# Graph attention on eight cores: weights in whole rows, bulk loads issued by ScalarE, new order of G and statistics

### What is the reference?

```python
h = jnp.maximum(_layernorm(x, axis=-1), 0.0)        # x: 4096 x 512
q = h @ W_q.T + b_q
k = h @ W_k.T + b_k
v = h @ W_v.T + b_v
z = (q @ k.T) / sqrt(512)
s = where(z * adj == 0, -10000, z * adj)            # adj: 4096 x 4096 of 0 and 1
out = x + relu(softmax(s, axis=1) @ v)
```

### What does the change do?

The two weight matrices and the two biases lie side by side in one tensor of rows of 1026 floats, and each of the four chunks is one transfer with its own semaphore; x quad 1 (tiles 4 to 7) stays with SyncE behind chunk 3. The other loads of x, the adjacency, Wv and bv are issued by ScalarE, in between its own instructions, in place of SyncE. The products of G are ordered by high and low part of M. VectorE takes the low parts of M before the statistics of tile 7, and the statistics of tiles 8 to 15 earlier; ScalarE takes `rectify` of tiles 5 to 7 between the parts of G.

```diff
-W_COLS = DIM + 1
-W_PARTS = (slice(0, 1), slice(1, 2), slice(2, KC))
+W_COLS = 2 * DIM + 2
@@ SyncE
-            def load_w(i):
-                es = W_PARTS[i]
-                for w, rows in enumerate((wk_rows, wq_rows)):
-                    sp.dma_start(w_all[:, es, w, :], rows.rearrange("(e p) d -> p e d", p=P)[:, es, :]).then_inc(w_loaded[i], 16)
+            def load_w(e):
+                sp.dma_start(w_all[:, e, :], w_rows[e]).then_inc(w_loaded[e], 16)
@@
             load_first_x(0)
             load_first_x(1)
             load_w(2)
-            load_x(1)
+            load_w(3)
+            sp.dma_start(h_all[:, QUAD:2 * QUAD, :], x_quads[1]).then_inc(x_loaded[1], 16)
             turn_h(0)
             turn_h(2)
-            load_adj(0)
-            load_x(2)
-            load_adj(1)
-            load_x(3)
             turn_h(4)
             turn_h(6)
-            load_adj(2)
-            load_adj(3)
-            load_x(4)
             turn_p(0)
-            load_adj(4)
             turn_p(1)
-            load_x(5)
             turn_h(8)
             turn_h(10)
-            load_adj(5)
@@ TensorE
-            def project_g(half, c, ks):
-                for k in ks:
-                    if half == 0:
-                        pe.wait_ge(m_hi_ready, k + 1)
-                        pe.wait_ge(m_lo_ready, k + 1)
-                    for m, (a, b) in enumerate(HI_LO):
...
+            def project_g_high(half, c):
+                for k in range(KC):
+                    if half == 0:
+                        pe.wait_ge(m_hi_ready, k + 1)
+                    for b in (HI, LO):
...
+            def project_g_low(half, c):
+                for k in range(KC):
+                    if half == 0:
+                        pe.wait_ge(m_lo_ready, k + 1)
...
+            product_m(KC - 1, 3)
             pe.wait_ge(u_part_ready, KC)
             pe.matmul(u_bank[:, :], ones[:, :], u_part[:, :], start=True, stop=True).then_inc(u_row_ready, 1)
-            product_m(KC - 1, 3)
...
-            project_g(0, 0, range(KC - 1))
-            project_g(0, 2, range(KC - 1))
-            project_g(0, 0, range(KC - 1, KC))
-            project_g(0, 1, range(KC))
-            project_g(0, 2, range(KC - 1, KC))
-            project_g(0, 3, range(KC))
+            project_g_high(0, 0)
+            project_g_high(0, 2)
+            project_g_low(0, 0)
+            project_g_high(0, 1)
+            project_g_low(0, 1)
+            project_g_low(0, 2)
+            project_g_high(0, 3)
+            project_g_low(0, 3)
@@ ScalarE
             copy_row()
+            load_x(2)
+            load_adj(0)
             act.wait_ge(scale_ready, 1)
             for k in range(KC):
                 high_m(k)
-            for t in range(QUAD, 2 * QUAD):
-                rectify(t)
+            rectify(4)
             act.wait_ge(g_shift_ready, 1)
-            for c in range(KC):
-                high_g(0, c)
+            high_g(0, 0)
+            high_g(0, 1)
+            rectify(5)
+            high_g(0, 2)
+            high_g(0, 3)
+            rectify(6)
+            rectify(7)
             for t in range(QUAD, 2 * QUAD):
                 high_h(t)
+            load_x(3)
+            load_adj(1)
             for c in range(KC):
                 high_g(1, c)
-            for t in range(8, 10):
+            load_adj(2)
+            for t in range(8, 11):
                 rectify(t)
                 high_h(t)
+            load_adj(3)
             exp(0)
             high_p(0)
+            load_x(4)
             exp(1)
             high_p(1)
+            load_adj(4)
...
+                if n + 2 < UNITS:
+                    load_adj(n + 2)
+                if n in (QT, QT + 1):
+                    load_x(n + 2)
@@ VectorE
-            row_stats(4)
-            row_stats(5)
             add_u(3)
...
+            row_stats(4)
...
+            for k in range(KC):
+                low_m(k)
             row_stats(7)
-            low_m(0)
             moments(1)
-            for k in range(1, KC):
-                low_m(k)
...
-            for c in range(KC):
-                low_g(0, c)
+            low_g(0, 0)
+            low_g(0, 1)
+            row_stats(8)
+            low_g(0, 2)
+            low_g(0, 3)
+            row_stats(9)
             dot_u(2)
             dot_u(3)
             for t in range(QUAD, 2 * QUAD):
                 low_h(t)
+            row_stats(10)
+            row_stats(11)
+            moments(2)
...
-            row_stats(8)
             evacuate(0, 0)
-            row_stats(9)
-            row_stats(10)
+            row_stats(12)
             evacuate(1, 0)
-            row_stats(11)
-            moments(2)
-            for c in range(KC):
-                low_g(1, c)
+            row_stats(13)
+            low_g(1, 0)
+            low_g(1, 1)
+            row_stats(14)
+            low_g(1, 2)
+            low_g(1, 3)
+            row_stats(15)
+            moments(3)
```

More of the change, by code:

```diff
@@ L63, with adj_preln_attention @@
 WV_AT = 12
-def adj_preln_attention(nc, x, adj_t, wk_rows, wq_rows, wv_t, bv, out):
+def adj_preln_attention(nc, x, adj_t, w_rows, wv_t, bv, out):
     ctx = ExitStack()
@@ L138, in adj_preln_attention @@
         hT = h_turned[:, 0:2 * H_TURNED].rearrange("p (b h t s k n) -> p b h t s k n", b=2, h=2, t=QUAD, s=2, k=KC)
-        w_all = h_turned[:, H_TURNED:H_TURNED + 4 * KC * W_COLS].bitcast(F32).rearrange("p (k w n) -> p k w n", k=KC, w=2)
-        wk_all, wq_all = w_all[:, :, 0, 0:DIM], w_all[:, :, 1, 0:DIM]
-        b_cols = [w_all[:, :, j, DIM] for j in range(2)]
+        w_all = h_turned[:, H_TURNED:H_TURNED + 2 * KC * W_COLS].bitcast(F32).rearrange("p (k n) -> p k n", k=KC)
+        wk_all, wq_all = w_all[:, :, 0:DIM], w_all[:, :, DIM:2 * DIM]
+        b_cols = [w_all[:, :, 2 * DIM + j] for j in range(2)]
         m_pair = o_sum[:, :, :].rearrange("p t n -> p (t n)").bitcast(F16).rearrange("p (s k n) -> p s k n", s=2, k=KC)
@@ L184, in adj_preln_attention @@
         turns_of_o = [(c, range(KC), ht_bank) for c in range(QT - 1)] + [(QT - 1, range(0, 2), ht_bank), (QT - 1, range(2, KC), o_bank[0])]
-        w_loaded = [sem(f"w_loaded{i}") for i in range(len(W_PARTS))]
+        w_loaded = [sem(f"w_loaded{i}") for i in range(KC)]
         x_first_loaded = [sem(f"x_first_loaded{i}") for i in range(2)]
@@ L264, in batch_of @@
             return next(b for b, tiles in enumerate(ROOTS) if t in tiles)
-        def w_part(e):
-            return min(e, 2)
         def tile_runs(bank):
@@ L287, in load_first_x @@
                 sp.dma_start(h_all[:, ts, :], x_quads[0][:, ts, :]).then_inc(x_first_loaded[i], 16)
[L289 to L295, removed]
             def turn_h(t):
@@ L353, in _ @@
                 turn_p(n - 1)
-                if n + 2 < UNITS:
-                    load_adj(n + 2)
                 for t in TURN_IN.get(n, ()):
                     turn_h(t)
[L358 to L364, removed]
                 if n == UNITS - 2:
@@ L422, in product_m @@
             def product_m(e, d):
-                pe.wait_ge(w_loaded[w_part(e)], 32)
+                pe.wait_ge(w_loaded[e], 16)
                 mm = pe.matmul(m_bank[d][:, :], wq_all[:, e, d * P:(d + 1) * P], wk_all[:, e, :],
@@ L434, in edge_row @@
                     mm.then_inc(edge_row_ready, 1)
-            def project_g(half, c, ks):
+            def project_g_high(half, c):
                 bank, at = g_slot(half, c)
-                for k in ks:
+                for k in range(KC):
                     if half == 0:
                         pe.wait_ge(m_hi_ready, k + 1)
+                    for b in (HI, LO):
+                        pe.matmul(tile_runs(bank[:, at]), m_pair[:, HI, k, c * P:(c + 1) * P],
+                                  hT[:, 0, 0, 2 * half:2 * half + 2, b, k, :], start=(k == 0 and b == HI), stop=False)
+            def project_g_low(half, c):
+                bank, at = g_slot(half, c)
+                for k in range(KC):
+                    if half == 0:
                         pe.wait_ge(m_lo_ready, k + 1)
-                    for m, (a, b) in enumerate(HI_LO):
-                        mm = pe.matmul(tile_runs(bank[:, at]), m_pair[:, a, k, c * P:(c + 1) * P],
-                                       hT[:, 0, 0, 2 * half:2 * half + 2, b, k, :],
-                                       start=(k == 0 and m == 0), stop=(k == KC - 1 and m == 2))
+                    mm = pe.matmul(tile_runs(bank[:, at]), m_pair[:, LO, k, c * P:(c + 1) * P],
+                                   hT[:, 0, 0, 2 * half:2 * half + 2, HI, k, :], start=False, stop=(k == KC - 1))
                 if c % 2:
@@ L541, in _ @@
             for c in range(KC):
-                project_g(1, c, range(KC))
+                project_g_high(1, c)
+                project_g_low(1, c)
             score(0, 1)
@@ L583, in _, with load_x, load_adj @@
             sc = nc.scalar
+            x_quads = x.rearrange("(g p t) d -> g p t d", p=P, t=QUAD)
+            def load_x(g):
```

(57 more changed lines are left out.)

### What did one profiled run look like?

The page is one execution under the profiler, slowest core; times in us unless marked ns, Lnnn a source line. Parts: engine busy times, 40 slices in busy tenths (PEclk is TensorE's granted clock), DMA queues, the critical chain, the costliest instruction groups (busy, mean ns, idle before and its releaser), DMA issues.

```text
span 232.5 us, 3070 instructions; the slowest of 8 cores (228.4 to 232.5 us)
## 1 busy us (share of the span) xinstructions
PE 219.0 (94%) x1038; PEld 106.8 (46%) x1038; DVE 156.2 (67%) x338; ACT 106.1 (46%) x182; POOL 46.3 (20%) x115
## 2 busy tenths in 40 slices
PE   8959979989999679999999999999999999989993
PEld 7222356564444234444444444444444444545672
DVE  0189292987999995699884955646385965653633
ACT  3348275465819704749435537182644404051000
POOL 1000040032053027636723074321000000000000
PEclk9997979999999999999999999999999999999999
DMA  4885993287399999299999999989086194413211
GB/s 131 253 309 119 211 302 124 57 171 318 63 230 252 235 215 270 93 208 228 213 256 203 236 219 243 156 196 229 15 182 128 52 113 161 90 26 67 90 42 48
DMA packets 72831, 39.26 MB, mean 169 GB/s; under 512 B 67184, under 2 KB 67440, under 8 KB 71792
## 3 DMA queue, kind: packets, MB, share of 16 engines
q1 hardware_dynamic: 72816, 39.07, 74.2%
HBM read 21.24 MB, written 1.05 MB: 96 GB/s over the span
## 4 chain that ended last, share of the span: by engine, by line
PE 66%; DVE 12%; DMA 9%; issue 4%; ACT 4%; SPq 2%; DVEq 0%; ACTq 0%
PE o_bank L474 27%; PE z_bank L461 27%; DMA h_turned<-wq_rows 5%; PE z_bank L500 4%; PE z_bank L424 3%; DMA pT<-p_pair 2%; DVE s_buf L823 2%; DMA h_turned<-h_all 2%; SPq L283 2%; DVE mask L817 1%; ACT r_buf L604 1%; PE o_bank L443 1%; PE z_bank L474 1%; DVE stats L739 1%; PE ht_bank L432 1%
## 5 line engine op out<-in xcount | busy, mean ns | idle before, releaser
L461 PE MATMUL z_bank<-h_turned,g_pair 128*128 128x512 f16 x384 | 85.6, 379 | 2.5 <-DMA h_turned<-h_all 2.5
L474 PE MATMUL o_bank<-h_all,pT 128*128 128x512 f16 (+1 forms) x384 | 82.9, 372 | 1.7 <-DMA pT<-p_pair 1.7
L461 PEld LDWEIGHTS z_bank<-h_turned,g_pair 128*128 128x128 f16 x384 | 37.1, 98 | 48.8 <-issue 4.0
L474 PEld LDWEIGHTS o_bank<-h_all,pT 128*128 128x128 f16 x384 | 37.5, 98 | 44.2 <-DMA pT<-p_pair 2.2
L638 ACT ACTIVATE s_buf<-s_buf,exp_bias,kappa 128x1024 f32<-128x1024 f32 x16 | 19.8, 1240 | 64.0 <-DVE neg_exp_bias L831 64.0
L809 DVE SCALAR_TENSOR_TENSOR s_buf<-z_bank,q_bias,adj_buf 128x512 f32<-128x512 f32 x32 | 23.6, 748 | 23.2 <-PE z_bank L461 23.1
L836 DVE TENSOR_TENSOR p_pair<-s_buf,p_pair 128x1024 f16<-128x1024 f32 x16 | 19.6, 1223 | 11.8 <-ACT p_pair L649 11.7
L407 POOL TENSOR_TENSOR h_all<-r_buf,h_all 128x512 f16<-128x512 f32 x16 | 19.6, 1227 | 33.4 <-ACT h_all L616 33.2
L739 DVE BATCH_NORM_STATS2 stats<-h_all 128x6 f32<-128x512 f32 x32 | 20.5, 681 | 2.8 <-DMA h_all<-x 2.8
L395 POOL TENSOR_TENSOR newton<-rstd 128x4 f32<-128x4 f32 x21 | 5.8, 276 | 71.6 <-DVE rstd L732 70.5
L424 PE MATMUL z_bank<-h_turned 128*128 128x512 f32 x32 | 16.7, 651 | 2.5 <-DMA h_turned<-wq_rows 2.5
(11 more groups left out here) (110 smaller groups left out, 182.3 us busy)
## 6 DMA issues: line engine op xcount, KB each, us to landing
adj_buf<-adj_t SPq DMA_DIRECT2D x16, 512.0 KB, 4.8
h_all<-x SPq DMA_DIRECT2D x7, 1024.0 KB, 7.6
h_all<-x SPq DMA_DIRECT2D x2, 512.0 KB, 9.4
wv_all<-wv_t SPq DMA_DIRECT2D x1, 1024.0 KB, 7.5
wv_all<-x SPq DMA_DIRECT2D x1, 1024.0 KB, 5.6
out<-wv_all SPq DMA_DIRECT2D x3, 256.0 KB, 2.4
h_turned<-wk_rows SPq DMA_DIRECT2D x2, 256.5 KB, 3.9
h_turned<-wq_rows SPq DMA_DIRECT2D x2, 256.5 KB, 5.0
```

The source lines that it names most:

```text
L461: mm = pe.matmul(tile_runs(z_bank[i % Z_BANKS][:, :]), g_pair[:, b, k, c * P:(c + 1) * P], hT[:, k_group % 2, half, :, a, k, :], start=(k ...
L474: mm = pe.matmul(bank[:, cols], pT[n % 2][:, b, j, :], h_pair[:, GROUP_TILES * k_group + j, a, cols], start=(j == 0 and m == 0), stop=(j = ...
```

### How long did it take before?

| | before |
|---|---|
| time, median of 3 | 235.68 us (235.09 to 236.79) |
| the profiled execution's own time | 234.26 us |
| its span on the slowest core, core 7 | 232.5 us (cores 228.4 to 232.5) |
| TensorE busy | 219.0 us, 94% |
| VectorE busy | 156.2 us, 67% |
| ScalarE busy | 106.1 us, 46% |
| GpSimd busy | 46.3 us, 20% |

### What was expected?

TensorE never idles from about 100 us, so only the head, waiting for the last weights, counts. Terms -4.4 - 1.3 + 0.5 + 2 = -3.2, with some clock loss returned about -3.6: 232.1 us, range 229.6 to 235.4.

### What happened to the run time?

Slower: a run takes 13.6% more time than it did.

| | before | changed |
|---|---|---|
| time, median | 236.24 us | 268.12 us |
| ratio, with its 95% interval | | 1.136 (1.129 to 1.143) |
| the profiled execution's own time | 234.26 us | 268.01 us |
| its span on the slowest core | 232.5 us | 266.2 us (core 5) |
| TensorE busy | 219.0 us | 224.1 us |

What follows compares the result with a forecast made beforehand.

Steps and rivals of the forecast that it cites:

- Earlier weights: Head: chunks 2 and 3 split, in whole rows, land earlier; norm product starts near 23 instead of 27.39, gaining about 4.4 us.
- Low parts of M ahead of statistics: Head, before the projection of G: taking tile 7's statistics and the moments from ahead of them gains 1.3 us more.
- the 2.5 us given back for issues and sharing: Costs set against the head's gains: 0.5 us for ACT's exposed issues, 2 us for loads sharing DMA engines with second transposes.
- That the change can only pay or cost in the head: From about 100 us TensorE is never idle, so gain or loss only before first transposed h half and first p.
- 2 us for sharing between loads and transposes: Head, second transposes (4.68 us before): x quad 3 and an adjacency unit, 1.5 MB, issued just ahead, may add 2 us.
- ScalarE's issues, 0.5 us of them exposed: Head: ACT pays 0.43 to 0.95 us per issue; two just ahead of M's high part expose 0.5 us.
- The way to the other side: Before first weighing: late quad 3, adjacency and ACT's issues delay first exponentials, TensorE waits for p; 237.5 us; slower 0.11.

### Why was the prediction wrong?

The forecast was a gain of 3.6 us, to 232.1 us, all of it in the head; measured were 268.1 us. The main cause of the outcome is that the loads of x and the adjacency, issued by ScalarE, run on a second DMA queue beside SyncE's transposes, and the transposes come late. With the issuing engine of the loads put back alone, the changed kernel took 232.4 us, 0.988 of the kernel before (0.979 to 0.997); with only the issuing engine changed, the kernel before took 267.2 us, as long as the fully changed one (268.1 us). Of the 33.7 us between the profiled spans, 28.8 are TensorE's added waits for DMA, most of it for transposed p (26.4 us against 1.7), and 5.1 are added busy time, 4.5 of it in the two weighings (the products with h) that follow the long stalls at a lower granted clock.

- **Earlier weights: right.** The forecast was that chunks 2 and 3, split and in whole rows, let the norm product start near 23 us in place of 27.4. Chunk 2 landed at 13.7 us and chunk 3 at 15.6, and it started at 22.7 us.
- **Low parts of M ahead of statistics: right as an order, unseen in the time.** They started at 24.8 us in place of 29.6. The products ahead of G ended at 25.7 us, but G waited 5.4 us for the first transposes of h, which the forecast took as landed. With the loads back with SyncE, G started at 27.1 us, and the kernel took 232.4 us. That this is near the forecast of 232.1 us is chance: without the 2.5 us given back for issues and sharing, the forecast's own terms make a gain of 6.1 us, and that kernel gained 2.4 us (0.6 to 5.0 by its interval). TensorE waited there for the low part of G (2.8 us) and for transposed h (3.5 us), so the head's gain did not all reach the end.
- **That the change can only pay or cost in the head: this step failed.** It was read from TensorE's being busy for 50.00 of 50.00 us from 100 to 150 us before. That says that nothing waits there as things are, not that nothing can. Each unit has one transpose of p that TensorE needs two units later, and these landed in 5.0 us at the median with one queue. In the changed kernel one landed after 26.9 us, behind a transpose of h that took 27.4 us, and TensorE stood still for 19.2 us from about 129 us on. Moving only the loads from unit 4 on to ScalarE, which are all behind the head, took the kernel that has them all with SyncE from 232.4 to 245.6 us.
- **2 us for sharing between loads and transposes: the term was put at one place alone.** It was set for the second transposes of h, and there it came near: they landed after 6.9 and 4.4 us, against 4.5 and 4.7 before, and TensorE waited 3.7 us for them, against 2.5. The first transposes of h (10.3 us against 4.7) and those of p had no term at all, and theirs are the added waits: 5.4 us for h and 24.7 us for p.
- **What such sharing does: two things were missing.** First, sharing is not by bytes. In a run of DMA alone, transposes of 256 B packets beside loads of 8 KB packets got 12 of some 286 GB/s, 1.4 packets to one, and the slowest landed after 19.5 us, against 9.5 us when the same transposes and loads alternated on one queue. Second, with transposes in flight when loads arrive, both queues together at times moved less than half of their usual rate: 66 and 76 GB/s in the changed kernel between 128 and 136 us, 54 and 71 in a run of DMA alone. Single 8 KB packets took up to 8.0 us in that stretch of the changed kernel and up to 9.2 us on another core. Of those over 2 us it had 129 among the 6,144 of ScalarE's queue on its eight cores and none among 2,048 of SyncE's, and the kernel before 11 in 8,192. How the loss divides between the two is not shown.
- **ScalarE's issues, 0.5 us of them exposed: small, as forecast.** The 24 issues took 0.33 to 0.46 us but for one of 1.28 us, 9.7 us in all, and ScalarE's issues are 0% of the chain that ended last.
- **The way to the other side** was named (late loads and issues hold back the first exponentials so that TensorE waits for p) but priced at 237.5 us. That TensorE would wait for p was right. What was missing in it is the transposes themselves. The first p was given to its transpose at 66.8 us against 61.0 before, which is the share of late inputs (of which late transposes of h are a part). The p of the next unit was given at 69.3 us and then took 15.5 us to land, against 5.0.

Cutting the loads' rows to 2 KB in the changed kernel gave 272.8 us: the longest transpose of p came sooner (16.9 us), but that of h ahead of G later (15.9 us against 10.3), and TensorE waited for DMA 38.2 us in place of 35.5. In the run of DMA alone, too, the stage with small rows ended as late as that with large ones (25.1 and 25.8 us). The one queue of the kernel before worked as a schedule: a transpose stood behind the loads issued ahead of it, and behind no others. Who issues a load was thus not a matter of an engine's time but of order. The Trainium skill says, in "DMA: Bandwidth & Descriptors", section "Issuing engines are not separate DMA queues", that issuing from several engines saves only the time of issuing, since all run on the same 16 DMA engines. The sum of the stages agrees in the main (29.2 us on one queue, 25.8 on two); the order of landing does not stay.

What is not settled: what puts the DMA engines into the low rate. It came with all other engines idle, so neither their work nor GpSimd's on SBUF is needed, and past the head such low rates were seen only with both queues pending; beyond that the runs don't tell. Nor was the kernel run with the loads in SyncE's queue at the times at which ScalarE issued them; that the second queue alone makes transposes late is shown by the run of DMA alone.

### What carries over to other kernels?

Before moving bulk loads off the queue that carries latency-critical small-packet transfers (DMA transposes above all), ask what then orders the two; an issue took some 0.4 us of an engine, and the price of moving the loads alone was 32.4 us for the kernel (267.2 us against 234.8). A stretch in which the bounding engine is never idle shows only that its inputs are in time as they are: list what must arrive in it, and how much slack each has, before calling it safe. When a change has parts for different stages, time by itself the part that changes who shares a resource.

### What did the runs show of the hardware?

- At the usual rate two queues with work shared the DMA engines about packet for packet: 554 transpose packets to 401 load packets of 8 KB, 3,214 to 2,002 with 2 KB. Transposes alone moved 175 GB/s, beside 8 KB packets 12, beside 2 KB packets 48. In the low-rate stretches it was otherwise: 508 transpose packets to 43 of 8 KB in the changed kernel from 128 to 136 us, 370 to 44 in the run of DMA alone from 52 to 60 us.
- Two queues of loads without transposes cost nothing: 8 MB in 29.2 us, where 4 MB on one queue took 17.0.
- Transposes in flight beside arriving loads of another queue can bring both down for several microseconds, with 8 KB packets of up to 9.2 us against 0.31 at the median. The lowest 4 us with both pending, in steps of 0.25 us, were at 45 to 81 GB/s on the eight cores of the changed kernel, and at 30 to 102 in the run of DMA alone with eight transposes and 5 MB of loads on two queues. With one queue the lowest 4 us between 60 and 160 us of the kernel before were at 107 to 139. It did not happen at every meeting of the two: in the run with four transposes and four loads on two queues the lowest were at 115 to 219.
- The DMA share is time of packets, not bytes: it was 1.20 at 66 GB/s and 2.36 at 71, so it does not show the low rate; GB/s does.
